# Byte-wide group records with a later zero fill, and three of 32 one-hots on ScalarE, in a graph-network kernel

**Trace summary.** The page is one execution under the profiler, slowest core; times in us unless marked ns, Lnnn a source line. Parts: engine busy times, 40 slices in busy tenths (PEclk is TensorE's granted clock), DMA queues, the critical chain, the costliest instruction groups (busy, mean ns, idle before and its releaser), DMA issues.

```text
span 13356.7 us, 249717 instructions
## 1 busy us (share of the span) xinstructions
PE 5261.5 (39%) x79518; PEld 4408.0 (33%) x79519; DVE 8848.4 (66%) x10842; ACT 2458.2 (18%) x6330; POOL 6181.9 (46%) x6129
## 2 busy tenths in 40 slices
PE   0003333233465656555656565659222222222222
PEld 0003233232344544454445444542222222222221
DVE  2208999999898998899889998984333333333333
ACT  0000000000464136413651266112000000000000
POOL 4202223233674037502760177000777777777776
PEclk9855566565657975698569855985555555555555
DMA  9992111110577867786778777865000000000001
GB/s 278 293 264 57 48 45 53 40 53 20 198 264 276 301 230 263 270 295 235 263 265 301 243 262 256 306 241 205 7 7 7 7 7 7 7 7 7 7 7 8
DMA packets 782359, 1973.09 MB, mean 148 GB/s; under 512 B 190135, under 2 KB 467089, under 8 KB 781937
## 3 DMA queue, kind: packets, MB, share of 16 engines
q1 hardware_dynamic: 342800, 1236.56, 28.4%
q0 software_dynamic: 267184, 499.62, 11.8%
q10 hardware_dynamic: 172210, 234.42, 6.9%
HBM read 1089.71 MB, written 880.12 MB: 147 GB/s over the span
## 4 chain that ended last, share of the span: by engine, by line
DVE 28%; POOL 20%; issue 16%; DMA 12%; PE 11%; ACTq 8%; DVEq 3%; ACT 2%; POOLq 0%; SPq 0%
POOL arena L772 19%; DVE arena L1156 7%; ACTq L1292 7%; DMA edge_feature_rows<-arena,staged_to 6%; PE ps L1533 5%; DMA arena<-group_source_rows 4%; DVE arena L978 3%; DVE arena L980 3%; DVE arena L916 2%; DVEq L1168 2%; DVE arena L1145 2%; ACT arena L1341 2%; DMA arena<-node_relation_table,arena 2%; PE ps L1548 1%; PE ps L1549 1%
## 5 line engine op out<-in xcount | busy, mean ns | idle before, releaser
L772 POOL DMA_INDIRECT arena<-node_relation_table,arena x3180 | 3014.6, 948 | 1964.0 <-issue 1964.0
L1145 DVE TENSOR_SCALAR arena<-arena,pcol 128x3968 bf16<-128x3968 uint8 x572 | 2485.1, 4344 | 276.0 <-DMA arena<-group_source_rows 149.5
L760 POOL DMA_INDIRECT edge_feature_rows<-arena,staged_to x2288 | 2206.5, 964 | 815.7 <-issue 500.3
L1518 PE MATMUL ps<-arena 128*128 x18304 | 1687.1, 273 | 1221.2 <-ACT arena L1341 791.5
L1586 PE MATMUL ps<-arena 128*128 128x32 bf16 x19080 | 926.2, 194 | 3071.7 <-issue 2484.3
L1156 DVE TENSOR_TENSOR arena<-iota_h,block_dst 128x4096 bf16<-128x4096 bf16 x888 | 2030.7, 2287 | 134.9 <-issue 102.2
L1586 PEld LDWEIGHTS ps<-arena 128*128 128x128 bf16 x19080 | 838.8, 108 | 3159.9 <-issue 3158.9
L1518 PEld LDWEIGHTS ps<-arena 128*128 128x128 bf16 x18304 | 1370.4, 134 | 1538.3 <-issue 1532.3
L1533 PE MATMUL ps<-arena 128*128 128x98 bf16 x28416 | 1440.6, 207 | 1025.3 <-DVE arena L1156 939.5
L1341 ACT CAST arena<-ps 128x784 bf16<-128x784 f32 x2288 | 1840.9, 816 | 0.0
L1250 DVE COPY arena<-arena 128x15 int32 x212 | 40.4, 190 | 2677.4 <-DMA arena<-node_relation_table,arena 2677.4
(11 more groups left out here) (264 smaller groups left out, 5277.9 us busy)
## 6 DMA issues: line engine op xcount, KB each, us to landing
arena<-edge_feature_rows SPq DMA_DIRECT2D x888, 784.0 KB, 4.5
arena<-group_source_rows SPq DMA_DIRECT2D x572, 512.0 KB
group_records<-zero_row ACTq DMA_DIRECT2D x12, 19003.5 KB, 175.1
edge_feature_rows<-zero_row SPq DMA_DIRECT2D x25, 3920.0 KB
node_relation_table<-arena SPq DMA_DIRECT2D x98, 765.0 KB, 3.4
arena<-node_relation_table,arena POOLq DMA_INDIRECT x3180, 2.3
edge_feature_rows<-arena,staged_to POOLq DMA_INDIRECT x2288
arena<-in_edge_attr SPq DMA_DIRECT2D x25, 1000.0 KB, 13.6
```

The costliest lines, as they stand in the source:

```text
L760: pool.indirect_dma_start(edge_rows, bass.IndirectOffsetOnAxis(ap=staged_to[:, par, j:j + 1], axis=0), got[:, par, j, :], None).then_inc(s ...
L772: pool.indirect_dma_start(rows2[:, h, u, :], None, tab2, bass.IndirectOffsetOnAxis(ap=staged[:, h, u:u + 1], axis=0)).then_inc(s_rows[h], 16)
L1145: v.tensor_scalar(oh_src[:, par, 0:most, 0:P], rows[:, 0:most, :], pcol1[:, 0:1], None, ALU.is_equal)
L1518: last = pe.matmul(ps[:, 2 * j + e // 4, e % 4 * FW:(e % 4 + 1) * FW], oh_src[:, par, j * GE + e, 0:P], xb[:, bass.ds(wins[j], 1), :].rear ...
```

**Old kernel.**

| what | value |
|---|---|
| median of the timed runs | 13351.83 us |
| the profiled execution's own time | 13358.62 us |
| its span in the trace | 13356.7 us |
| VectorE (DVE) busy | 8848.4 us, 66% |
| GpSimd (POOL) busy | 6181.9 us, 46% |
| TensorE (PE) busy | 5261.5 us, 39% |
| ScalarE (ACT) busy | 2458.2 us, 18% |
| HBM written | 880.12 MB |

**Computes.**

```python
def _gcn_layer(nodes, senders, receivers, update_fn):
    n = update_fn(nodes)
    ...                                   # degrees by segment_sum of ones
    n = n * jax.lax.rsqrt(jnp.maximum(sender_deg, 1.0))[:, None]
    n = jax.ops.segment_sum(n[senders], receivers, num_segments=num_nodes)
    return n * jax.lax.rsqrt(jnp.maximum(receiver_deg, 1.0))[:, None]
...
e = jnp.concatenate([z_src, z_e, z_dst], axis=1) @ Wa.T
msg = jnp.einsum('ei,eio->eo', h_src, W_rel[rel_type]) * e
h_out = jax.ops.segment_sum(msg, dst, num_segments=n_nodes)
x = _layernorm(x + _L0_gnn_ref(...)); x = _layernorm(x + _L1_gnn_ref(...))
```

**Patch.** A group record was nine 4-byte floats (eight source numbers and a row number); it is now ten bytes (the row number in two bytes). An area is 64000 records and no longer 65536, so the fill is 63 MB in place of 234 MB. It is issued in ten parts by SyncE, one behind the record load of each of the first ten batches, and no longer in twelve parts by ScalarE ahead of the batches. VectorE writes the row number bytes once ahead of the batches (an iota of GpSimd before), and the masking after the gather works on bytes and one row-number tile.

In the second pass, VectorE makes 29 of the 32 one-hots. ScalarE makes three: |dst - i| for each, then relu(1 - |dst - i|) for all three at once. TensorE waits for both.

```diff
-AREA = 65536
+AC = 3
+AREA = 64000
...
-    RAWF = GE + 1
-    FILL_G = 41
-    FILLS = 12
+    RAWF = GE + 2
+    FILL_G = 150
+    FILLS = 10
...
-    group_raw = nc.dram_tensor("group_records", (SPARE + NREAL, RAWF), F32).ap()
+    group_raw = nc.dram_tensor("group_records", (SPARE + NREAL, RAWF), U8).ap()
...
 @block.sync
-            batches(sp, span_records)
+            def records_and_fill(i, h):
+                span_records(i, h)
+                sp.dma_start(fill[:, bass.ds(i * 2 + h, 1), :, :].rearrange("p q r n -> p (q r) n"),
+                             zeros[:, None, :].to_broadcast((P, FILL_R, FILL_G * RAWF))).then_inc(s_fill, 16)
+
+            with sp.Fori(0, FILLS // 2) as i:
+                for h in HALVES:
+                    records_and_fill(i, h)
+            with sp.Fori(FILLS // 2, PIECES // 2) as i:
+                for h in HALVES:
+                    span_records(i, h)
+            span_records(PIECES // 2, 0)
...
 @block.gpsimd
-            pool.iota(raw[:, :, :, GE], [[NGRP, NSUP], [1, SETS]], base=0, channel_multiplier=SETS,
-                      allow_small_or_imprecise_dtypes=True).then_inc(s_pool, 1)
...
 @block.vector
+            v.wait_ge(s_stack, 16 * 6)
+            link(v.tensor_copy(g_row_i, giota[:, :]))
+            link(v.tensor_scalar(g_row_lo, g_row_i, 255, None, ALU.bitwise_and))
+            link(v.tensor_scalar(g_row_hi, g_row_i, 8, None, ALU.logical_shift_right))
+            v.tensor_copy(raw[:, :, :, GE], g_row_lo[:, None, :].to_broadcast((P, NSUP, SETS)))
+            v.scalar_tensor_tensor(out=raw[:, :, :, GE + 1], ...)
...
-            link(v.tensor_tensor(turned_bits, turned_bits, mask_i[:, :, :, None].to_broadcast((P, TT, P, RAWF)),
-                                 ALU.bitwise_and))
-            v.tensor_tensor(turned_raw[:, :, :, GE], turned_raw[:, :, :, GE], spare, ALU.add).then_inc(s_masked, 1)
-            v.tensor_copy(lo_sb, turned_raw[:, :, :, 0:GE].rearrange("p a g k -> p a k g")).then_inc(s_lo, 1)
+            link(v.scalar_tensor_tensor(out=row_no, in0=turned_raw[:, :, :, GE + 1], scalar=256.0,
+                                        in1=turned_raw[:, :, :, GE], op0=ALU.mult, op1=ALU.add))
+            link(v.tensor_tensor(row_no, row_no, kept, ALU.mult))
+            v.tensor_tensor(row_no, row_no, spare, ALU.add).then_inc(s_masked, 1)
+            v.tensor_tensor(lo_sb, turned_raw[:, :, :, 0:GE].rearrange("p a g k -> p a k g"),
+                            kept[:, :, None, :].to_broadcast((P, TT, GE, P)), ALU.mult).then_inc(s_lo, 1)
...
-                    v.tensor_tensor(oh_dst[:, par, :, :].rearrange("p v (n t) -> p v n t", t=2),
+                    v.tensor_tensor(oh_dst[:, par, AC:SLOTS, :].rearrange("p v (n t) -> p v n t", t=2),
...
 @block.scalar
-            for q in range(FILLS):
-                act.dma_start(fill[:, q, :, :], zeros[:, None, :].to_broadcast((P, FILL_R, FILL_G * RAWF))
-                              ).then_inc(s_fill, 16)
...
+                    act.activation(act_dst[:, par, :], dst_f.rearrange("p s v -> p (s v)")[:, bass.ds(slot, AC)],
+                                   ACT.Identity, bias=block_shift[:, bass.ds(b, 1)]).then_inc(s_adst, 1)
+                    act.wait_ge(s_mm2, b + (l * NB + 1))
+                    act.wait_ge(s_adst, b * 2 + (l * 2 * NB + 1))
+
+                    for c in range(AC):
+                        last = act.activation(oh_dst[:, par, c, :], iota_h[:, :], ACT.Abs,
+                                              bias=act_dst[:, par, c:c + 1], scale=-1.0)
+                    last.then_inc(s_adst, 1)
+                    act.wait_ge(s_adst, b * 2 + (l * 2 * NB + 2))
+                    act.activation(oh_dst[:, par, 0:AC, :], oh_dst[:, par, 0:AC, :], ACT.Relu, bias=ones[:, 0:1],
+                                   scale=-1.0).then_inc(s_oha, 1)
...
 @block.tensor
                         pe.wait_ge(s_ohd, i * BUFS + (l * NB + m + 3))
+                        pe.wait_ge(s_oha, i * BUFS + (l * NB + m + 1))
```

More of the change, by code:

```diff
@@ L30 @@
 BUFS = 6
+AC = 3
 BIG = 8388608.0
-WSHIFT = 65536.0
-AREA = 65536
+AREA = 64000
+WSHIFT = float(AREA)
 def ceil_div(a, b):
@@ L84, in build @@
     assert (SUP * P + WINDOWS * (GE - 1)) // GE <= NGRP and SLOTS == 32 and GE == 8 and SETS == 4
-    assert MOST_GROUPS + P <= AREA == WSHIFT and NREAL % P == 0 and TT * P * P <= AREA + NREAL and WSHIFT * (WINDOWS + 1) < BIG and TT * P < 1024 and NB <= 2 * P and NB % BUFS == 0
+    assert MOST_GROUPS + P <= AREA and AREA % P == 0 and NREAL < 65536 and 2 * NSUP < 256 and NGRP == 512 and NREAL % P == 0 and TT * P * P <= AREA + NREAL and WSHIFT * (WINDOWS + 1) < BIG and TT * P < 1024 and NB <= 2 * P and NB % BUFS == 0
     tab2 = nc.dram_tensor("node_relation_table", (P * WINDOWS * R, ROW2), F32).ap()
@@ L241, in build @@
         g_val = carve(BSUP * SETS).rearrange("p (s a) -> p s a", s=BSUP)
+        g_row_i = carve(SETS, I32)
+        g_row_lo = carve(SETS, I32)
+        g_row_hi = carve(SETS, I32)
         g_far = carve(BSUP * SETS).rearrange("p (s a) -> p s a", s=BSUP)
         area(AT_C, AT_C + C_W)
-        raw = carve(NSUP * SETS * RAWF).rearrange("p (s a f) -> p s a f", s=NSUP, a=SETS)
+        raw = carve(NSUP * SETS * RAWF, U8).rearrange("p (s a f) -> p s a f", s=NSUP, a=SETS)
         dst2 = carve(NSUP * 2 * SLOTS, BF16).rearrange("p (s v) -> p s v", s=NSUP)
@@ L252, in build @@
         lo_sb = carve(TT * GE * P, U8).rearrange("p (a k g) -> p a k g", a=TT, k=GE)
-        turned_raw = carve(TT * P * RAWF).rearrange("p (a g f) -> p a g f", a=TT, g=P)
-        kept_i = carve(TT * P, I32).rearrange("p (a g) -> p a g", a=TT)
-        mask_i = carve(TT * P, I32).rearrange("p (a g) -> p a g", a=TT)
+        turned_raw = carve(TT * P * RAWF, U8).rearrange("p (a g f) -> p a g f", a=TT, g=P)
+        kept = carve(TT * P).rearrange("p (a g) -> p a g", a=TT)
+        row_no = carve(TT * P).rearrange("p (a g) -> p a g", a=TT)
         spare = carve(TT * P).rearrange("p (a g) -> p a g", a=TT)
@@ L309, in build @@
         edge_pair = sb("edge_pair", [P, 2], I32)
+        act_dst = sb("act_dst", [P, 2, AC])
         small = sb("small", [P, 8])
@@ L452, in build @@
         s_bdst = sem("block_dst_made")
+        s_adst = sem("act_block_steps_done")
+        s_oha = sem("block_onehots_made_by_act")
         s_xb = sem("node_parts_ready")
@@ L575, in span_records @@
                              zero_row[:, None, :].to_broadcast((P, ZR, ROWG))).then_inc(s_zero_rows, 16)
-            batches(sp, span_records)
+            fill = group_raw.rearrange("(p q r g) f -> p q (r g f)", p=P, q=FILLS, g=FILL_G)
+            fill = fill.rearrange("p q (r n) -> p q r n", r=FILL_R)
+            zeros = zero_row[:, :].bitcast(U8)[:, 0:FILL_G * RAWF]
+            def records_and_fill(i, h):
[9 more added lines that the diff above has]
+            span_records(PIECES // 2, 0)
             sp.dma_start(first[0:CP, :], rec.rearrange("(p q r) f -> p q r f", q=CQ, r=P)[:, :, 0, 1]
@@ L714, in _ @@
                     pool.sem_inc(s_srt_free, 1)
-            pool.wait_ge(s_stack, 16 * 6)
-            pool.iota(raw[:, :, :, GE], [[NGRP, NSUP], [1, SETS]], base=0, channel_multiplier=SETS,
-                      allow_small_or_imprecise_dtypes=True).then_inc(s_pool, 1)
-            pool.wait_ge(s_pool, 5)
             pool.wait_ge(s_fill, 16 * FILLS)
@@ L904, in _ @@
                 link(v.memset(seg_mask[:, s * WINDOWS:s * WINDOWS + 1], 0.0))
+            v.wait_ge(s_stack, 16 * 6)
[3 more added lines that the diff above has]
+            v.tensor_copy(raw[:, :, :, GE], g_row_lo[:, None, :].to_broadcast((P, NSUP, SETS)))
+            v.scalar_tensor_tensor(out=raw[:, :, :, GE + 1], in0=iota[:, 0:NSUP, None].to_broadcast((P, NSUP, SETS)),
+                                   scalar=2.0, in1=g_row_hi[:, None, :].to_broadcast((P, NSUP, SETS)),
+                                   op0=ALU.mult, op1=ALU.add)
             c0 = state["n"]
@@ L1027, in _ @@
                                         op0=ALU.mult, op1=ALU.add))
-            link(v.tensor_tensor(kept_i, set_rest[:, :, None].to_broadcast((P, TT, P)),
+            link(v.tensor_tensor(kept, set_rest[:, :, None].to_broadcast((P, TT, P)),
                                  iota[:, None, :].to_broadcast((P, TT, P)), ALU.is_gt))
-            link(v.tensor_scalar(mask_i, kept_i, -1.0, None, ALU.mult))
-            link(v.tensor_scalar(not_kept, kept_i, -1.0, 1.0, ALU.mult, ALU.add))
+            link(v.tensor_scalar(not_kept, kept, -1.0, 1.0, ALU.mult, ALU.add))
             v.wait_ge(s_spare, 1)
@@ L1090, in _ @@
             v.wait_ge(s_turn_ld, 16 * TT)
-            turned_bits = turned_raw.bitcast(I32)
-            link(v.tensor_tensor(turned_bits, turned_bits, mask_i[:, :, :, None].to_broadcast((P, TT, P, RAWF)),
-                                 ALU.bitwise_and))
-            v.tensor_tensor(turned_raw[:, :, :, GE], turned_raw[:, :, :, GE], spare, ALU.add).then_inc(s_masked, 1)
```

(16 more changed lines are left out.)

**Effect.** New time over old: 0.946, so faster.

The kernel after takes 12631.05 us (median of 2 runs, 12627.51 to 12634.58) against 13351.83 us: ratio 0.946, 95% interval 0.9419 to 0.9501. The span of its trace is 12625.7 us, 731 us shorter.

What follows compares the result with a forecast made beforehand. It took ScalarE's queue, held by the fill, and piece loads to bound the start, and VectorE's one-hots and sums the second pass. 13352 - 680 (start) - 130 (second pass) = 12540 us, range 12380 to 12760 us.

Steps and rivals of the forecast that it cites:

- the discount from 178 to 130 us: Second pass: 178 us from shorter VectorE one-hots over 888 blocks, taken as 130 us because ScalarE may set the pace.
- ScalarE's steps: Second pass: ScalarE's work per block sums to 2.06 us, 2.35 to 2.6 us with register load and waits, level with VectorE.
- The stall behind the fill: Start: VectorE's 489 us standstill behind ScalarE's queue, held by issuing the fill, goes once the fill leaves that queue.
- the fill would hide in the batches: Batches: the 63 MB fill in ten parts should hide where about 50 GB/s is moved against 280 at the start.
- The piece loads: Start: pieces load alone, a GpSimd wait falls from 20 to about 7 us, giving 165 us, plus some 20 in weight loads.
- The 8 us for the byte masking: Ahead of the second passes: masking gathered records as bytes gives perhaps 8 us.
- The second pass: VectorE's one-hots and sum set the pace; without three slots a block falls from 2.67 to 2.47 us, 178 us over 888.
- The way to the other side: Second pass: ScalarE's dependent steps take 3.6 us a block without overlap, 826 us lost, 13500 us; chance of slower 0.01.

**Why the prediction held its time, and where it was wrong.**

The prediction was 12540 us, range 12380 to 12760; the kernel takes 12631 us, a ratio of 0.946 (0.9419 to 0.9501). The main cause of the gain is that 234 MB of zero fill no longer stand in ScalarE's queue ahead of the batches, where they held ScalarE for 1029 us and VectorE behind it for 489 us. Of 731 us by the traces, 656 us were won before the first second pass, and 73 us in the four layers' second passes. The predicted time held because of this first part. For the second passes the path was wrong, and the discount from 178 to 130 us brought the term nearer to what came by luck: it was made for ScalarE's pace, and with ScalarE's steps unchanged and only VectorE's register load moved, the second passes took 64 us less.

**The stall behind the fill: right.** It said that VectorE's 489 us wait, while ScalarE's queue issued 234 MB, would go. The batches, from first to last, fell from 2696.1 to 2210.3 us: 486 us. That the fill would hide in the batches was right too, and nearly so at the old size: with 234 MB issued late, the DMA engines moved 268 GB/s beside the batches, the batches took 30 us longer and the layers' second passes began 26 us later. With the 63 MB fill issued early by ScalarE they began 95 us later, from slower piece loads, and VectorE had no stall. Either half of the change alone gives most of the 656 us: 561 us for the small size at the old place, 630 us for the new place at the old size.

**The piece loads: right, a little too high.** It estimated 165 us for the piece loads and 20 us for the weights, 185 us. The first batch came 162 us earlier. With the 36-byte records kept and their fill issued late it came 174 us earlier, so 12 us went to what the change puts ahead of the batches on VectorE: a wait of 8.9 us for the weights and 3.3 us for the row number bytes. The 8 us for the byte masking came out as 8 us.

**The second pass: the step that failed.** It said that VectorE sets the pace with its one-hots and sums, so that 0.2 us less is 0.2 us less in each of 888 blocks, 178 us, and took 130 us for ScalarE's sake. The traces gave 73 us. The step took all of the 2.67 us a block as VectorE's own pace, though one-hots and sum are 2.55 us of it, and left the gaps marked "issue" (31 us in 150 blocks) without an explanation. They were the end of a wait: in every second block VectorE stood for TensorE and then loaded a window number into a register, 0.88 us from the end of the matmuls to the sum. One of the two one-hots of a pair lies on that path, the other beside it, so three slots off VectorE are worth 0.2 us per pair, 89 us. The test was to load the register ahead of the waits. With all 32 one-hots on VectorE this one moved line took the kernel from 12708 to 12433 us, and with ScalarE's three one-hots from 12631 to 12575 us.

The 16 us between 89 and 73 us are not settled. VectorE's waits for `block_dst` grew from 32.6 to 60.9 us with the change, and TensorE's matmuls, which waited only for VectorE's one-hots and for DMA before, now waited for VectorE's sum in 143 blocks, and TensorE's weight loads for ScalarE's relu in 63 (75 us of idle time). Each could cover the 16 us, but no run took one away alone.

**ScalarE's steps: single terms too small, their sum as estimated.** It put them at 0.2, three times 0.31 and 0.58 us on top of the old 0.35 us, 2.06 us in all, from a row of 0.286 us for 98 columns, and with the register load and the waits at 2.35 to 2.6 us. The trace has 0.281, 0.391 and 0.615 us; back to back the three took 0.99 us. From one block's first step to the next block's, ScalarE took 2.39 us where it waited for no other engine. In the kernel as changed the chain through TensorE hid this. With the register load ahead of the wait, two blocks took 5.00 us, 2.39 us of ScalarE's steps and 2.61 us with a wait of 0.41 us for VectorE's one-hots, and the three one-hots on ScalarE cost 142 us against none; two of them instead gained 78 us (12355 against 12433 us, on two chips; 76 us by the traces). The Trainium skill, "ScalarE: Activation LUTs", section "What ACT_TABLE_LOAD costs", states about 280 ns + 0.833 ns per column for an ACTIVATE whose bias is a column of SBUF. An estimate by that is 387 ns for 128 columns, 600 ns for 384 and 282 ns for 3, and the trace agrees with 391, 615 and 281 ns.

**The way to the other side: did not come.** It named a chain of ScalarE steps of 3.6 us a block. Even where ScalarE's steps were on the path, with the register load first, a block took 2.5 us.

**What to carry to other kernels.**

An "issue" gap in front of an instruction that waits for another engine and takes a loaded register can be the end of a path through that engine: measure from the end of the last matmul to the start of its consumer, and look up the load's own rows in the queue of the engine. If they stand between the two, as here in 0.88 us in both kernels, put the load ahead of the wait before taking work off the engine. When work moves to a second engine, add up its instructions with their fixed part at their real size: here, with the register load ahead of the waits, the third of three moved one-hots turned a gain of 78 us into a loss of 142 us. A fill that only late work needs belongs behind the first loads of a stage with idle DMA engines, and there its size counts little (here 30 us of the batches for 234 in place of 63 MB).

**What the runs showed of the hardware.**

From the end of the 32 matmuls to the start of the sum passed 0.88 us with the register load between, in the kernel before and in the kernel after alike. The load itself took 0.31 us and the two register operations and the assertion with it 0.28 us. Ahead of the waits the load ran beside the one-hots (one starts at 5001.7 us, within one-hots that run from 5001.62 to 5003.90 us) and cost nothing that the trace shows. The Trainium skill, "DMA: Bandwidth & Descriptors", section "Latency and other measured facts", gives about 600 ns as the floor of a `tensor_load`; the 888 loads of the kernel before took 299 to 336 ns each, and for this kernel the measurement decides.

That moving the load would close not only the gap ahead of the sum but also the one behind it was not expected. The two gaps, 0.18 to 0.27 us ahead of every second sum and 0.21 to 0.32 us behind it, were 197 us in 888 blocks, and the kernel with all 32 one-hots on VectorE gained 275 us.

ScalarE's DMA issue was held by its own large fills. The twelve issues of 19 MB in the kernel before (ns min/median/max, first and last start):

```profile
L1292 ACTq DMA_DIRECT2D group_records<-zero_row x12: 464/84168/97557, 13.2 to 869.4; - x12
```

The first took 0.46 us and each later one 73 to 98 us, so ScalarE was not free for its own work. Ten issues of 6.2 MB on the same queue took 31 us in the median. With the 234 MB in parts on SyncE's queue, 1.1 ms of full DMA engines (268 and 246 GB/s) made the batches 30 us longer than with 63 MB (2240.2 against 2210.3 us from the start of the first to that of the last).
